# Gated attention with routed experts: end of attention reordered, and four idle products ahead of the tiles

### What does this kernel compute?

```python
def attention(query, key, value, bias, amask, pad):      # 64 sequences of 64 tokens, E=128, H=16 heads, D=8
    q, k, v = heads(query @ Wq.T + bq), heads(key @ Wk.T + bk), heads(value @ Wv.T + bv)
    scores = einsum('bhtd,bhsd->bhts', q, k) * D ** -0.5 + amask
    scores = where(pad, -inf, scores) + bias + bias
    return merge(softmax(scores) @ v) @ Wo.T + bo

def experts(x):                                          # 4096 tokens, 8 experts, F=512
    e = argmax(x @ Wr.T + br)                            # one expert per token
    h = relu(x @ W1[e].T + b1[e])
    return h @ W2[e].T + b2[e]

x = x + tanh(g_xattn) * attention(layernorm(x), ctx, ctx, ...)
out = x + tanh(g_ffn) * experts(layernorm(x))
```

### Which lines change?

In steps 32 and later VectorE reads the sums (attention's output product, the logits, the ranks) before it normalises the attention output and takes the maximum of the scores; in earlier steps the order stays. The weight blocks alternate between the layers: even blocks are first-layer, odd ones second-layer. ScalarE's filler transfers are issued in step 40, before that step's weight copies, where they were issued in step 41. Behind the table TensorE reads the register words first, then runs four products of 128x128 by 128x512 in f32 whose results nothing reads, and then waits for the biases and the last weights.

```diff
     W_LOOP = 2 * NE - 2
+    WARM = 4
...
+        def weights(w):
+
+            return w % 2, w // 2
+
+        def lows_of(w):
+
+            return (w + 1) // 2
...
             def keep_weights(w):

                 act.wait_ge(s("ewT_done"), w + 1)
-                dst, cols = (w1hi if w < NE else w2T), slice((w % NE) * F, (w % NE + 1) * F)
-                nc.scalar.copy(dst[:, cols], weight_bank(w)).then_inc(s("ew_hi"), 1)
+                layer, e = weights(w)
+                nc.scalar.copy((w1hi, w2T)[layer][:, e * F:(e + 1) * F], weight_bank(w)).then_inc(s("ew_hi"), 1)
...
-                if n == COUNTED + 1:
+                if n == COUNTED:
                     clear_tails()
                 for w in weights_of(n):
                     keep_weights(w)
...
+                def normalise_and_maximum():
+
+                    p = n - 4
+                    if live(p):
...
+                        v.reciprocal(rden[:, b], o[:, :, :, 8]).then_inc(s("rden_set"), 1)
...
+                    p = n - 2
+                    if live(p):
...
+                        v.tensor_reduce(negmax[:, b], score[:, b], AX.X, ALU.max, negate=True).then_inc(s("max_set"), 1)
...
+                def read_sums():
+
+                    if live(n - 9):
+                        wait(dve, "rank_done", n - 8)
...
+                        v.scalar_tensor_tensor(out=x2, in0=y_ps, scalar=at(gate_tok, p),
+                                               in1=tile_of(x_all, p), op0=ALU.mult, op1=ALU.add).then_inc(s("x2_set"), 1)
...
+                        v.tensor_tensor(logit[:, b], logit_ps, br_all[:], ALU.add).then_inc(s("logit_set"), 1)
...
+                        v.tensor_tensor(place2[:, b], rank_ps, onehot[:, b], ALU.mult).then_inc(s("rank_read"), 1)
+
+                if n < NP:
+                    normalise_and_maximum()
+                    read_sums()
+                else:
+                    read_sums()
+                    normalise_and_maximum()
...
+            def split_weights(w):
+
+                layer, e = weights(w)
+                if layer == 0:
+                    dve.wait_ge(s("ew_hi"), w + 1)
+                    v.tensor_tensor(w1lo[:, e * F:(e + 1) * F], weight_bank(w), w1hi[:, e * F:(e + 1) * F], ALU.subtract
+                                    ).then_inc(s("ew_lo"), 1)
...
                 for w in weights_of(n):
-                    if w < NE:
-                        dve.wait_ge(s("ew_hi"), w + 1)
-                        cols = slice(w * F, (w + 1) * F)
-                        v.tensor_tensor(w1lo[:, cols], weight_bank(w), w1hi[:, cols], ALU.subtract
-                                        ).then_inc(s("ew_lo"), 1)
+                    split_weights(w)
...
+            for w in range(W_LOOP, 2 * NE):
+                split_weights(w)
...
                 if w >= 4:
                     pe.wait_ge(s("ew_hi"), w - 3)
-                    pe.wait_ge(s("ew_lo"), min(w - 3, NE))
+                    pe.wait_ge(s("ew_lo"), lows_of(w - 3))
+                layer, e = weights(w)
                 for c in range(FC):
-                    last = tr(weight_bank(w)[:, c * P:(c + 1) * P],
-                              (w1raw if w < NE else w2raw)[:, (w % NE) * FC + c, :], ident[:])
+                    last = tr(weight_bank(w)[:, c * P:(c + 1) * P], (w1raw, w2raw)[layer][:, e * FC + c, :], ident[:])
...
             pe.wait_ge(s("table_set"), 2)
+            words = [pe.value_load(table_e[0:1, turn:turn + 1], min_val=0, max_val=(1 << TB * EB) - 1)
+                     for turn in range(NT // TB)]
+            for _ in range(WARM):
+                mm(b4[:, :], ident[:], w1raw[:, 0:FC, :].rearrange("p c d -> p (c d)"), start=True, stop=True)
             pe.wait_ge(s("b1pick_set"), 3)
             pe.wait_ge(s("b2pick_set"), 3)
             pe.wait_ge(s("b_set"), 3)
             pe.wait_ge(s("ew_hi"), 2 * NE)
             pe.wait_ge(s("ew_lo"), NE)
-
-            words = [pe.value_load(table_e[0:1, turn:turn + 1], min_val=0, max_val=(1 << TB * EB) - 1)
-                     for turn in range(NT // TB)]
```

More of the change, by code:

```diff
@@ L777, in step @@
                                            op0=ALU.mult, op1=ALU.add).then_inc(s("score_set"), 1)
[L778 to L820, removed]
+                def normalise_and_maximum():
+                    p = n - 4
+                    if live(p):
+                        b = (par - 4) % 2
+                        wait(dve, "o_done", p + 1)
+                        wait(dve, "oT_done", p - 1)
+                        o = o_ps.rearrange("p (r c) -> p r c", c=32)[:, :, 0:18].rearrange("p r (h c) -> p r h c", c=9)
+                        v.reciprocal(rden[:, b], o[:, :, :, 8]).then_inc(s("rden_set"), 1)
+                        wait(dve, "rden_set", p + 1)
+                        v.tensor_tensor(attn[:, b].rearrange("p (r h) d -> p r h d", h=2), o[:, :, :, 0:8],
+                                        rden[:, b].rearrange("p r (h o) -> p r h o", o=1).to_broadcast([P, PR, 2, D]),
+                                        ALU.mult).then_inc(s("attn_set"), 1)
+                    p = n - 2
+                    if live(p):
+                        b = (par - 2) % 2
+                        wait(dve, "score_set", p + 1)
+                        wait(dve, "maxparts_set", p - 1)
+                        v.tensor_reduce(negmax[:, b], score[:, b], AX.X, ALU.max, negate=True).then_inc(s("max_set"), 1)
@@ new lines, in read_sums @@
+                def read_sums():
+                    if live(n - 9):
+                        wait(dve, "rank_done", n - 8)
+                    if live(n - 8) and edge(n):
+                        wait(dve, "logit_done", n - 7)
+                    p = n - 5
+                    if live(p):
+                        x2 = row[:, (phase - 5) % VB, W_X:W_X + E]
+                        wait(dve, "row_set", p - VB + 1)
+                        if edge(n):
+                            wait(dve, "y_done", p + 1)
+                        v.scalar_tensor_tensor(out=x2, in0=y_ps, scalar=at(gate_tok, p),
+                                               in1=tile_of(x_all, p), op0=ALU.mult, op1=ALU.add).then_inc(s("x2_set"), 1)
+                    p = n - 8
+                    if live(p):
+                        b = (par - 8) % 2
+                        v.tensor_tensor(logit[:, b], logit_ps, br_all[:], ALU.add).then_inc(s("logit_set"), 1)
+                    p = n - 9
+                    if live(p):
+                        b = (par - 9) % 2
+                        v.tensor_tensor(place2[:, b], rank_ps, onehot[:, b], ALU.mult).then_inc(s("rank_read"), 1)
```

### What did one profiled run look like?

One profiled execution on the slowest core, in us unless ns is written; L12 is line 12 of the kernel. 1 busy time (PEld: TensorE's weight loads), 2 busy tenths in 40 slices (PEclk: granted clock), 3 DMA queues, 4 the chain that ended last, 5 costly groups with the idle time before them and its releaser, 6 DMA issues. The chain is left out here.

```text
span 373.7 us, 13501 instructions
## 1 busy us (share of the span) xinstructions
PE 316.6 (85%) x4529; PEld 258.1 (69%) x4529; DVE 242.4 (65%) x798; ACT 229.0 (61%) x674; POOL 213.7 (57%) x365
## 2 busy tenths in 40 slices
PE   1568499999999999999999996767499999999991
PEld 0456477787888878787878775555377777777770
DVE  4775278799999999999999898493223323333220
ACT  1355367999898989899999974563133333333330
POOL 6517846767777777878787866362024443334442
PEclk9996879999999999999999999896589999999997
DMA  5654975353444535353535320002201111211100
GB/s 124 174 180 117 366 170 118 77 124 88 104 112 94 124 84 135 75 143 75 141 74 139 74 73 17 18 22 84 60 24 52 53 54 54 59 58 50 54 22 0
DMA packets 85815, 34.24 MB, mean 92 GB/s; under 512 B 70077, under 2 KB 81767, under 8 KB 85750
## 3 DMA queue, kind: packets, MB, share of 16 engines
q1 hardware_dynamic: 81600, 28.50, 30.5%
q0 software_dynamic: 2272, 4.33, 3.3%
q10 hardware_dynamic: 1878, 0.54, 0.7%
HBM read 28.41 MB, written 5.41 MB: 91 GB/s over the span
## 5 line engine op out<-in xcount | busy, mean ns | idle before, releaser
L472 POOL DMA_INDIRECT out_dram<-ffn_tiles,tile_in x39 | 37.8, 969 | 74.7 <-DVE ffn_tiles L968 74.4
L436 POOL TENSOR_TENSOR bias_m<-bias_in,halfmask 128x1024 f32<-128x1024 f32 x32 | 75.4, 2356 | 1.7 <-DMA bias_in<-in_fside_Bx16xSxS_dram 1.6
L960 DVE TENSOR_TENSOR ffn_tiles<-bank,ffn_tiles 128x128 f16<-128x128 f32 x39 | 11.4, 292 | 66.1 <-ACT ffn_tiles L649 66.1
L1074 PE MATMUL scoreT_ps<-ident,score 128*128 128x128 f32 x256 | 50.4, 290 | 0.5 <-issue 0.4
L1076 PE MATMUL scoreT_ps<-maxT,pick 128*128 128x128 bf16 x256 | 48.2, 227 | 0.0
L1263 PE MATMUL bank<-w2T,ffn_tiles 128*128 x312 | 45.8, 291 | 0.0
L656 ACT ACTIVATE ffn_tiles<-score_ps 128x512 f32<-128x512 f32 x39 | 23.3, 597 | 34.7 <-PE score_ps L1252 34.7
L414 POOL DMA_INDIRECT routed_rows<-row_out,dest x32 | 33.0, 1032 | 19.1 <-issue 17.7
L774 DVE SCALAR_TENSOR_TENSOR score<-bias_m,score_ps 128x1024 f32<-128x1024 f32 x32 | 39.0, 1220 | 3.7 <-POOL bias_m L436 3.4
L1074 PEld LDWEIGHTS scoreT_ps<-ident,score 128*128 128x128 f32 x256 | 37.9, 148 | 4.8 <-issue 1.0
L1263 PEld LDWEIGHTS bank<-w2T,ffn_tiles 128*128 128x128 f32 x312 | 38.4, 194 | 2.6
(11 more groups left out here) (205 smaller groups left out, 875.1 us busy)
## 6 DMA issues: line engine op xcount, KB each, us to landing
bias_in<-in_fside_Bx16xSxS_dram SPq DMA_DIRECT2D x64, 256.0 KB, 3.7
tile_in<-routed_rows SPq DMA_DIRECT2D x39, 68.0 KB, 1.8
ctx_in<-in_ctx_dram SPq DMA_DIRECT2D x32, 64.0 KB, 3.3
w2raw<-in_L_ffn_W_dram SPq DMA_DIRECT2D x1, 2048.0 KB, 16.3
out_dram<-ffn_tiles,tile_in POOLq DMA_INDIRECT x39, 2.2
routed_rows<-row_out,dest POOLq DMA_INDIRECT x32, 2.9
routed_rows<-filler SPq DMA_DIRECT2D x5, 68.0 KB, 1.6
routed_rows<-filler ACTq DMA_DIRECT2D x4, 68.0 KB, 1.6
```

Of the source, the lines that this page charges most:

```text
L436: nc.gpsimd.tensor_tensor(bias_m[:, b], bias_in[:, b], halfmask[:, :].rearrange("p (a s) -> p a s", a=1).to_broadcast([P, H, T]), ALU.add) ...
L472: nc.gpsimd.indirect_dma_start(out=out_rows, out_offset=bass.IndirectOffsetOnAxis(ap=tile_in[:, buf, W_ID:W_ID + 1].bitcast(U32), axis=0), ...
L1074: mm(o, score[:, b, 2 * r:2 * r + 2, :].rearrange("p h s -> p (h s)"), ident[:], is_transpose=True, start=True, stop=False, skip_group_che ...
```

### How fast was the old version?

| | |
|---|---|
| time, median of 3 runs | 377.09 us (376.43 to 379.48) |
| the profiled execution's own time | 375.4 us |
| its span in the trace | 373.7 us |
| busy, share of the span | TensorE 85%, VectorE 65%, ScalarE 61%, GpSimd 57% |
| granted TensorE clock, 220 to 230 us, 230 to 240, 240 to 250 | 1.00, 0.83, 1.00 |
| the same, 250 to 260, 260 to 270, 270 to 280, 280 to 290 | 0.66, 0.64, 0.85, 1.00 |
| TensorE busy in those four stretches of 10 us | 8.29, 3.52, 10.00, 10.00 us |
| first tile load issued by SyncE | 261.66 us |

### What did the forecast say?

VectorE was to pace the late steps, then the chain count, table, weight copies, TensorE's start. Count 252.4 instead of 253.5, third hidden product 276.2 instead of 273.5: net plus 2.7, less some relief, plus 2.1 us; 379.2 us, range 375.2 to 382.8.

### Did it help?

Run time went up by 1.1%.

The changed kernel is slower: its time over that of the kernel before is 1.0113 (95% interval 1.0081 to 1.0144), 4.3 us on 377.3.

A forecast was written before the change was run, and what follows sets the result against it.

The forecast's parts named there:

- the way: Whole kernel: slower by 2.1 us; chances 0.14 faster by over 1%, 0.56 within 1%, 0.30 slower by over 1%.
- the order: Late attention steps: sums ahead of the maximum start value products up to 1.4 us sooner, maximum 0.5 us later; about 0.1 us gained.
- the products: Behind the register loads: four idle products, low clock at first, take 5.2 us; tiles start at 271.3, then run at high clock.
- Fills, block 10 and the plan: After the count: fills until about 256.4, block 10's copy 257.4, subtraction 258.1; planning, before at 255.3, starts 2.8 us later.
- The register loads: On TensorE before the tiles: 3.7 us read as five register loads, now following the last turned blocks (262.4), ending at 266.1.
- The blocks in turn: VectorE's late steps: one 0.6 us subtraction fewer in each of four steps, about 1.4 us gained by the last steps.
- block 8: Before the last ranks: a subtraction now stands there, taking back 0.4 us.

### Why the prediction's range held and its main term missed

The prediction was 379.2 us, slower by 2.1 us, in a range of 375.2 to 382.8. Measured was a ratio of 1.0113, about 381.6 us: the way and the range hold, the size is twice the one forecast, and the largest cost was not the one named. Part of that is luck: the forecast had about nothing for the order, 2.1 us for the products (5.2 us less 3.1 given back) and about 0.7 us for all the rest before it took something off. Measured by taking parts away, the order cost 3.4 us, the products 2.2 us, and the rest won 1.4 us, so two misses of opposite sign partly cancel.

**The main cause: the new order of VectorE.** With the order alone put into the kernel before, the ratio was 1.0075 (1.0041 to 1.0109), 2.8 us; with the old order back in the changed kernel, it fell from 1.0113 to 1.0023, 3.4 us. This is the largest part of the loss. The prediction had counted the order as 0.1 us in its favour. It set up to 1.4 us of earlier value products against 0.5 us of a later maximum, and did not say how these two make 0.1. The step of the forecast that failed is this term, the price of a maximum and a normalising that stand behind the sums. In step 32, the first one with the new order, the sums wait for TensorE's ranks (0.76 us idle), and normalising and the maximum are behind that wait. Counted from the scores of step 32, the maximum started 1.25 us later (2.88 us behind them, not 1.63), GpSimd's last masked bias, which the next scores need, 1.27 us later, and the scores of step 33 came 7.13 to 7.16 us behind those of step 32 in all five traces with the new order, against 6.35 to 6.36 in the three with the old.

**The rest of that cost is not shown step by step; it goes with the clock.** Those 0.8 us are less than the 2.8, and single executions do not show the whole: the count came 31.1 to 38.0 us behind the scores of step 32 in the five traces with the new order and 31.8 to 36.0 us in the three with the old, and the shortest was one with the new. Runs of the new order had a lower mean TensorE clock in all three pairs: 0.940 against 0.944, 0.928 against 0.937, 0.930 against 0.936 (the changed kernel, the same without the products, and the kernel before; only the last pair is known to be from one chip). At like clocks the order alone cost 1.1 us (1.9 us among the few runs at the lower ones). In the changed kernel TensorE was busy 2.15 of the 4 us from 224 to 228 us, 2.94 before, and the granted clock fell from 1.00 to the low level at once behind it, one step sooner than before; eight pairs of score transposes then ran at twice the spacing. The Trainium skill, on the page "TensorE: Matmul & The Clock Gate", in Part 1 on the clock gate, has the throttled state as the default that activity releases, and says that the point of change varies from run to run of one kernel; the traces agree with the second, as the clock fell behind or in this gap in two of the five executions with the new order, kernels that are alike up to there, and three others with the same gap (2.16 to 2.19 of 4 us busy) kept 1.00 in the 4 us behind it. That the new order brings a lower clock is thus an association over the runs, and that this gap is the reason is not shown.

**The idle products: right.** The forecast was 5.2 us for the four, ahead of the tiles, and a net loss: they took 5.56 us, and without them the ratio was 0.0059 lower, with either order, 2.2 us. In the traces they gave back 3.3 us of the 5.56 up to the third tile's hidden product: 5.39 us from the first transpose, where the forecast had 4.9, against 8.36 without them and 8.02 in the kernel before.

**Fills, block 10 and the plan: right on the path, small in the time.** The forecast was that the four fills ahead of block 10's copy, with its subtraction ahead of the plan, would put the plan 5.7 us behind the count instead of 2.0; it was 6.07. But with the old order and no idle products the rest of the change, this delay in it, ran at 0.9964 of the kernel before. The first transpose came 12.47 us behind the count in that kernel, 12.18 before: the last weight copy ended 2.3 us later behind the count, but the transpose followed it by 1.71 us, not 3.74, since the register loads no longer stand behind the wait for it. No run put the loads back by themselves. With the fills alone moved back to step 41 the ratio was 1.0091 (1.0055 to 1.0127), and the table came only 0.56 us sooner, because block 12's subtraction then stood behind them.

**The register loads: mis-sized.** They were forecast to begin when the last blocks were turned and take 3.7 us from there. The first idle product started 2.0 us behind the last turned block, and 3.5 us behind the copy of the table (264.98 to 268.50 us): the loads wait for the table and not for the last blocks, and TensorE's array turns blocks until 266.49 us beside them.

**The blocks in turn: the gain did not come in the trace.** The forecast was 1.4 us less, though the four subtractions of 0.6 us that it took out make 2.4 and it gave no reason for the difference, and 0.4 us back for block 8. From the sums of step 34 to the count it was 16.96 us against 16.79, both nearly all at the high clock. VectorE subtracts five blocks up to the count, not eight, but it then waited on ScalarE (0.97 us before the subtraction at 251.91 us), whose copies stand behind GpSimd's and its own work for the normalised rows. With the blocks by layer again in the changed kernel the ratio was 1.0105 (1.0044 to 1.0166, four runs), which decides nothing. What makes the change without the new order and the products 0.36% faster (0.04 to 0.67%) no run isolates.

### What carries over to other kernels?

An order meant for a draining pipeline can hurt in its first step, in which work that feeds other engines still runs: ask of every instruction that is put behind a wait who waits for it. Starting the new order a step or two later was not tried. Idle products for the clock have to win back their own time: here, behind the table and ahead of everything else, they took 5.56 us of mostly low clock and gave back 3.3. Whether they pay in a stretch in which TensorE waits anyway was not tried. When several parts change at once, look at which short instruction stands between two long waits on an in-order engine: here one subtraction tied the tile plan to ScalarE's transfers.

### What did the runs show of the hardware?

- A VectorE instruction of 0.20 to 0.24 us (128x8) took 2.19 us where it started behind GpSimd's 128x1024 product. In the kernel before it was the two-input rank (225.10), in the one after the one-input comparison to f16 (226.75), and both ended with GpSimd's product, at 227.3 and 228.9 us. The Trainium skill, "SBUF — State Buffer", in the section on its two separate sides, calls the port pair of these two engines an exclusive lock that the first one holds for its whole instruction; both rows agree. Not every instruction pays: in the kernel before the aggregate of the statistics, with one input, took its usual 0.17 us inside the product (at 225.00).
- The low clock can last through continuous work: in the changed kernel without the idle products TensorE was busy 4.00 of 4 us in two stretches at 0.50 (272 to 280 us), where the kernel before was back at 1.00 by 274 us.
- ScalarE issued four transfers with register addresses in 3.63 us (257.49 to 261.12) and copied nothing meanwhile; its next copy starts at 261.17.
